# Expert choice by max and find-index instructions, with the gate's matmuls and gelus one block earlier

**Trace summary.** How to read it: one execution, slowest core, us unless ns; L and a number is a source line. 1 busy time by engine, 2 the same in 40 slices (tenths; PEclk the granted TensorE clock), 3 DMA queues, 4 the chain that set the end, 5 groups by cost and what they waited for, 6 DMA issues and landing times.

```text
span 1727.0 us, 40335 instructions
## 1 busy us (share of the span) xinstructions
PE 1515.0 (88%) x16336; PEld 596.7 (35%) x16336; DVE 1472.0 (85%) x1614; ACT 1301.7 (75%) x1463; POOL 145.7 (8%) x159
## 2 busy tenths in 40 slices
PE   4799999997667999899899989998998999899886
PEld 2344454443332333233223323332332333233211
DVE  3677766664457999999899989989998998999898
ACT  1355555553357899799889989997998899799897
POOL 3021212222201000100100010000001000000100
PEclk8999999999898999999999999999999999999999
DMA  9999999995941874478087448718753772676034
GB/s 213 222 253 228 255 257 258 279 269 110 250 89 22 195 183 119 104 193 217 7 196 196 123 92 205 185 37 186 188 144 70 199 181 68 159 188 171 4 98 122
DMA packets 92636, 282.26 MB, mean 163 GB/s; under 512 B 13784, under 2 KB 14112, under 8 KB 90448
## 3 DMA queue, kind: packets, MB, share of 16 engines
q1 hardware_dynamic: 83744, 252.92, 59.5%
q0 software_dynamic: 8752, 27.34, 5.5%
HBM read 179.56 MB, written 100.66 MB: 162 GB/s over the span
## 4 chain that ended last, share of the span: by engine, by line
PE 57%; ACT 20%; issue 10%; DVE 7%; POOL 3%; DMA 3%; SPq 0%; POOLq 0%; DVEq 0%; ACTq 0%; PEldq 0%
PE ps L596 32%; ACT y_buf L708 17%; PE ps L558 7%; PE ps L570 6%; PE ps L435 4%; DVE big_h L947 3%; PE ps L445 2%; DMA big_h<-x 2%; POOL g_scratch L760 2%; POOL gt L771 1%; ACT big_f L699 1%; PE ps L492 1%; PE ps L497 1%; PE ps L509 1%; PE ps L535 1%
## 5 line engine op out<-in xcount | busy, mean ns | idle before, releaser
L708 ACT ACTIVATE y_buf<-ps,w_sel 128x1024 f32<-128x1024 f32 x576 | 621.7, 1113 | 80.3 <-PE ps L596 80.3
L596 PE MATMUL ps<-big_f,w_sel 64*64 64x512 f32 x4608 | 608.4, 618 | 79.4 <-ACT y_buf L708 79.4
L947 DVE SCALAR_TENSOR_TENSOR big_h<-y_buf,gate,big_h 128x2048 f32<-128x2048 f32 x288 | 661.7, 2348 | 1.0
L708 ACT ACTIVATE y_buf<-ps,w_cols 128x1024 f32<-128x1024 f32 x288 | 314.4, 1113 | 74.1 <-PE ps L596 38.8
L596 PE MATMUL ps<-big_f,w_sh 64*64 64x512 f32 x2304 | 306.1, 606 | 32.4 <-ACT y_buf L708 31.6
L947 DVE SCALAR_TENSOR_TENSOR big_h<-y_buf,big_h 128x2048 f32<-128x2048 f32 x144 | 325.1, 2287 | 10.4 <-ACT y_buf L708 8.6
L596 PEld LDWEIGHTS ps<-big_f,w_sel 64*64 64x64 f32 x4608 | 140.5, 134 | 456.2 <-ACT y_buf L708 313.5
L810 DVE CUSTOM_DVE_ANT_0 big_h<-big_h 128x576 f32<-128x576 f32 x256 | 178.0, 755 | 42.7 <-DMA big_h<-x 37.8
L929 DVE SCALAR_TENSOR_TENSOR big_h<-big_h,gt,ps 128x1024 f32<-128x1024 f32 x144 | 183.9, 1277 | 35.5 <-PE ps L558 35.1
L699 ACT ACTIVATE big_f<-ps,gt 128x1024 f32<-128x1024 f32 x144 | 159.5, 1108 | 19.6 <-PE ps L570 19.6
L435 PE MATMUL ps<-big_h,c_by 64*64 64x384 f32 x1536 | 145.4, 510 | 28.5 <-DMA big_h<-x 28.5
(11 more groups left out here) (151 smaller groups left out, 715.6 us busy)
## 6 DMA issues: line engine op xcount, KB each, us to landing
big_h<-x SPq DMA_DIRECT2D x128, 576.0 KB, 9.2
big_h<-x SPq DMA_DIRECT2D x144, 512.0 KB, 7.9
out<-big_h SPq DMA_DIRECT2D x144, 512.0 KB, 6.0
g_all<-g_scratch SPq DMA_DIRECT2D x32, 768.0 KB, 10.9
g_scratch<-g_all POOLq DMA_DIRECT2D x84, 256.0 KB, 8.3
g_scratch<-big_h POOLq DMA_DIRECT2D x12, 256.0 KB, 10.0
w_sel<-p_experts SPq DMA_DIRECT2D x32, 32.5 KB, 1.7
y_buf<-k_ws POOLq DMA_DIRECT2D x1, 512.0 KB, 11.2
```

The source lines that it names most:

```text
L596: i = mm(ps[to, 2 * c + q, :], w[rows, :], big_f[rows, v * PAIR + p * BANK:v * PAIR + (p + 1) * BANK], start=True, stop=True)
L708: a(y_buf[m % YBUFS][:, :, c, :], ps[:, 2 * c:2 * c + 2, :], ACT.Gelu, bias=bias).then_inc(s_gelu, 1)
L947: stt(hv, y_buf[m % YBUFS].rearrange("p q j n -> p q (j n)"), 0.5 if i < SBLOCKS else gate[:, k:k + 1], hv, MUL, ADD)\
```

**Starting point.**

| | before |
|---|---|
| median of 3 runs | 1731.04 us |
| profiled execution: time / span | 1728.67 us / 1727.0 us |
| TensorE matmul busy | 1515.0 us (88%) |
| VectorE busy | 1472.0 us (85%) |
| ScalarE busy | 1301.7 us (75%) |
| chain that ended last | TensorE 57%, ScalarE 20%, issue 10%, VectorE 7% |
| granted TensorE clock, mean | 0.98 |
| one image, from expert load to expert load | (1631.2 - 552.9) / 7 = 154.0 us |
| of it busy, 861 to 1015 us | TensorE 139.70, VectorE 148.69, ScalarE 135.97 us |

**Reference program.**

```python
gf = feats.mean(axis=(2, 3))
h1 = gelu(bn1(gf @ g1_w.T + g1_b))
a  = gelu(h1 @ ca_w1.T + ca_b1) @ ca_w2.T + ca_b2
h1 = h1 * sigmoid(2.0 * a)
h2 = gelu(bn2(h1 @ g2_w.T + g2_b))
scores = h2 @ g3_w.T + g3_b                    # 16 experts
vals, idx = top_k(scores, 4)
wts = softmax(vals / 2.0, axis=1)
out = sum over 2 shared experts of gelu(conv1x1(feats)) / 2
out += sum over the 4 chosen of gelu(conv1x1_e(feats)) * wts[e]
out += residual
```

**Change tried.** The four largest scores and their indices come from two instructions, `max` (the eight largest, sorted) and `max_index`, in place of a comparison of all pairs of scores, a rank and one-hot sums. `febias`, `alpha` and `scale2` are read at column b instead of being copied into `gt` first. All five matmuls of the gate and its gelus stand one block earlier in the programs of TensorE and ScalarE; the gate's steps on VectorE stay behind the same blocks. Three constants, no longer read, are not loaded.

```diff
 # TensorE
-                if i == 14:
+                if i == 13:
                     pe.wait_ge(s_ga, 4 * b + 2)
                     mm(ps[:, 4, 2:3], par["ca2"][:, :], ...)
-                if i == 16:
+                if i == 15:
                     pe.wait_ge(s_ga, 4 * b + 4)
                     mm(ps[:, 4, 8:8 + E], h2_wide[:, :], par["g3"][:, :], ...)
                 conv(m, 1)
-                if i == 12:
+                if i == 11:
                     pe.wait_ge(s_gd, 2 * b + 1)
                     mm(ps[:, 4, 0:1], par["g1"][:, :], gt[:, 0:1], ...)
-                if i == 13:
+                if i == 12:
                     ... ca1
-                if i == 15:
+                if i == 14:
                     pe.wait_ge(s_gd, 2 * b + 2)
                     mm(ps[0:C, 4, 3:4], par["g2"][:, :], gt[:, 4:5], ...)
 # ScalarE
                 gelu(m, 0)
-                if i == 13:
+                if i == 12:
                     ... gelu behind ca1
-                if i == 15:
+                if i == 14:
                     ... gelu behind g2
-                    a(h2_wide[:, :], con["before"][0:C, 0:P], ACT.Identity, bias=gt[0:C, 5:6], scale=0.0)
+                    a(h2_wide[:, :], par["g1"][0:C, :], ACT.Identity, bias=gt[0:C, 5:6], scale=0.0)
                 gelu(m, 1)
-                if i == 12:
+                if i == 11:
                     ... gelu behind g1
 # VectorE
-                    stt(hv, hv, gt[:, 11:12], ps[:, 4:6, :], MUL, ADD).then_inc(s_h, 1)
+                    stt(hv, hv, alpha[:, b:b + 1], ps[:, 4:6, :], MUL, ADD).then_inc(s_h, 1)
...
-                tt_(cmp_a[:, :, :], s_j, s_e, ALU.is_gt)
-                link(tt_(cmp_b[:, :, :], s_j, s_e, ALU.is_equal))
-                link(tt_(cmp_b[:, :, :], cmp_b[:, :, :], con["before"]..., MUL))
-                link(tt_(cmp_a[:, :, :], cmp_a[:, :, :], cmp_b[:, :, :], ADD))
-                link(v.tensor_reduce(rank[:, :], cmp_a[:, :, :], AX.X, ADD))
-                link(tt_(pick[:, :, :], con["slot"]..., over_k(rank[:, :]), ALU.is_equal))
-                link(tt_(picked[:, :, :], pick[:, :, :], over_k(con["index"][:, :]), MUL))
-                link(v.tensor_reduce(idxf[:, :], picked[:, :, :], AX.X, ADD))
-                ts(idx[:, :], idxf[:, :], float(E - 1), None, ALU.min).then_inc(s_idx, 1)
-                link(tt_(picked[:, :, :], pick[:, :, :], over_k(sc[:, :]), MUL))
-                link(v.tensor_reduce(val[:, :], picked[:, :, :], AX.X, ADD))
-                ts(expo[:, :], val[:, :], val[:, 0:1], LOG2E / TEMPERATURE, SUB, MUL).then_inc(s_expo, 1)
+                link(v.max(best[:, :], sc[:, :]))
+                v.max_index(idx[:, :], best[:, :], sc[:, :]).then_inc(s_idx, 1)
+                ts(expo[:, :], best[:, 0:TOPK], best[:, 0:1], LOG2E / TEMPERATURE, SUB, MUL).then_inc(s_expo, 1)
...
-                link(batch_parameters(b + 1))      # three copies into gt
-                fe_weights()
+                if b + 1 < B:
+                    fe_weights(b + 1)
```

More of the change, by code:

```diff
@@ L8 @@
 F32 = mybir.dt.float32
-I32 = mybir.dt.int32
+U32 = mybir.dt.uint32
 ALU = mybir.AluOpType
@@ L57 @@
 CQ = CG // 2
-CHAIN, GATE_CHAIN = 24, 16
+CHAIN, GATE_CHAIN = 24, 7
 GY = 64
@@ L162, in constants @@
     top = (c < C)[:, None]
[L163 to L166, removed]
     named = dict(by=by, bx=bx.reshape(HH, 4 * KR), iy=iy, ix=ix, ws=ws, wx=wx,
-                 grp_top=grp_top, grp_all=same, eye=eye, top=top, before=before, slot=slot,
-                 index=index)
+                 grp_top=grp_top, grp_all=same, eye=eye, top=top)
     return {"k_" + n: np.ascontiguousarray(a, dtype=np.float32) for n, a in named.items()}
@@ L238, in build @@
         con = {name: sb("c_" + name, [P, width]) for name, width in
-               (("ix", W), ("before", E * E), ("slot", TOPK * E), ("index", E))}
+               (("ix", W),)}
         par = {name: sb("w_" + name, [rows, width]) for name, rows, width in
@@ L252, in build @@
         sc = sb("sc", [P, E])
[L253 to L256, removed]
+        best = sb("best", [P, 8])
         expo = sb("expo", [P, TOPK])
@@ L259, in build @@
         gate = sb("gate", [P, TOPK])
-        idxf = sb("idxf", [P, TOPK])
-        idx = sb("idx", [P, TOPK], I32)
+        idx = sb("idx", [P, 8], U32)
         def sharing(shapes):
@@ L269, in build @@
         h2_wide, = sharing([("h2_wide", [C, P])])
-        cmp_a, cmp_b = sharing([("cmp_a", [P, E, E]), ("cmp_b", [P, E, E])])
         w_sel = sb("w_sel", [P, TOPK, E * E // 2])
@@ L699, in behind @@
                     a(big_f[:, v * PAIR:(v + 1) * PAIR].rearrange("p (a n) -> p a n", a=2), ps[:, 6:8, :], ACT.Gelu,
-                      bias=gt[:, 10:11], accum_out=gf_parts[:, v:v + 1]).then_inc(s_feat, 1)
+                      bias=febias[:, b:b + 1], accum_out=gf_parts[:, v:v + 1]).then_inc(s_feat, 1)
             def gelu(m, c):
@@ L722, in _ @@
                     act.wait_ge(s_ga, 4 * b + 3)
-                    a(h2_wide[:, :], con["before"][0:C, 0:P], ACT.Identity, bias=gt[0:C, 5:6], scale=0.0).then_inc(s_ga, 1)
+                    a(h2_wide[:, :], par["g1"][0:C, :], ACT.Identity, bias=gt[0:C, 5:6], scale=0.0).then_inc(s_ga, 1)
                 gelu(m, 1)
-                if i == 12:
+                if i == 11:
                     act.wait_ge(s_mm, 5 * b + 1)
@@ L928, in behind, with fe_weights @@
                     hv = h_q[:, :, pair_cols(b, v)]
-                    stt(hv, hv, gt[:, 11:12], ps[:, 4:6, :], MUL, ADD).then_inc(s_h, 1)
[L931 to L939, removed]
+                    stt(hv, hv, alpha[:, b:b + 1], ps[:, 4:6, :], MUL, ADD).then_inc(s_h, 1)
+            def fe_weights(b):
+                ts(fe_b[:, :], par["fe64"][:, :], scale2[:, b:b + 1], None, MUL).then_inc(s_par, 1)
             def add(m):
@@ L967, in gate_choice @@
                 link(tt_(sc[:, :], ps[:, 4, 8:8 + E], par["g3b"][:, :], ADD))
-                s_j = sc[:, :].rearrange("p (a j) -> p a j", a=1).to_broadcast([P, E, E])
-                s_e = sc[:, :].rearrange("p (e a) -> p e a", a=1).to_broadcast([P, E, E])
-                tt_(cmp_a[:, :, :], s_j, s_e, ALU.is_gt)
-                link(tt_(cmp_b[:, :, :], s_j, s_e, ALU.is_equal))
-                link(tt_(cmp_b[:, :, :], cmp_b[:, :, :], con["before"][:, :].rearrange("p (e j) -> p e j", e=E), MUL))
-                link(tt_(cmp_a[:, :, :], cmp_a[:, :, :], cmp_b[:, :, :], ADD))
-                link(v.tensor_reduce(rank[:, :], cmp_a[:, :, :], AX.X, ADD))
-                over_k = lambda t: t.rearrange("p (a e) -> p a e", a=1).to_broadcast([P, TOPK, E])
-                link(tt_(pick[:, :, :], con["slot"][:, :].rearrange("p (k e) -> p k e", k=TOPK), over_k(rank[:, :]),
-                         ALU.is_equal))
-                link(tt_(picked[:, :, :], pick[:, :, :], over_k(con["index"][:, :]), MUL))
-                link(v.tensor_reduce(idxf[:, :], picked[:, :, :], AX.X, ADD))
-                ts(idx[:, :], idxf[:, :], float(E - 1), None, ALU.min).then_inc(s_idx, 1)
-                link(tt_(picked[:, :, :], pick[:, :, :], over_k(sc[:, :]), MUL))
-                link(v.tensor_reduce(val[:, :], picked[:, :, :], AX.X, ADD))
-                ts(expo[:, :], val[:, :], val[:, 0:1], LOG2E / TEMPERATURE, SUB, MUL).then_inc(s_expo, 1)
+                link(v.max(best[:, :], sc[:, :]))
+                v.max_index(idx[:, :], best[:, :], sc[:, :]).then_inc(s_idx, 1)
+                ts(expo[:, :], best[:, 0:TOPK], best[:, 0:1], LOG2E / TEMPERATURE, SUB, MUL).then_inc(s_expo, 1)
             def gate_weights(b, link):
@@ L991, in gate_weights @@
                 link(ts(gate[:, :], ex[:, :], gt[:, 8:9], None, MUL))
-                link(batch_parameters(b + 1))
-                fe_weights()
-            batch_parameters(0).then_inc(s_gchain, 1)
-            dve.wait_ge(s_gchain, 1)
-            fe_weights()
+                if b + 1 < B:
+                    fe_weights(b + 1)
+            fe_weights(0)
             behind(-1)
@@ L1001, in _ @@
                 if i == 0:
-                    link, n_chain = chained(s_gchain, 1 + b * GATE_CHAIN)
+                    link, n_chain = chained(s_gchain, b * GATE_CHAIN)
                 add(m)
```

**Estimate beforehand.** Away from the gate the TensorE and ScalarE loop was taken to set the pace. Removing 4.3 us of gate waits less 0.9 us given back leaves 3.4 us an image, 27 us for eight: 1731 - 27 = 1704 us, range 1697 to 1715.

**Outcome.** New time over old: 0.9781, so faster.

The changed kernel takes 1692.93 us (median of 4 runs, 1689.43 to 1697.45) against 1730.97 us before: a ratio of 0.9781, 95% interval 0.9762 to 0.9799, 38.0 us less where 27 us were forecast, and 4 us below the low end of the range.

A forecast was written before the change was run, and what follows sets the result against it.

The forecast's parts named there:

- ScalarE waits 4.3 us an image for VectorE, at the gate, and the change takes all of it away: At the gate, three ScalarE waits an image, together 4.3 us, were to go entirely, as VectorE saves 5.5 us.
- 5.5 us of savings on VectorE: At the gate, 3.1 us an image from the shorter choice, plus the wait for ca2 shrinking from 2.8 to about 0.4 us.
- What VectorE saves beyond the 4.3 us brings nothing, since the loop of TensorE and ScalarE then binds: Once ScalarE's wait at the gate is gone, further VectorE savings, the three copies included, were to gain nothing.
- 0.9 us is given back, since the gate's gelu and widening copy no longer run in ScalarE's spare time: At the gate, gelu and widening copy were to push the half-blocks behind them, costing some 0.9 us with handovers.
- The three copies bring nothing: Sparing VectorE the three parameter copies was to gain nothing, as part of its savings beyond ScalarE's wait.
- The strongest way to no gain: TensorE and ScalarE arrive at `g2` before the sigmoid is done: At g2, both stand up to two blocks, 4.7 us; net loss 0.4 us an image, 1734 us; chance of slower 0.03.

**Why the forecast fell short: a second wait, hidden under a slow clock.**

The main cause of the gain is that VectorE reaches the accumulations behind the gate sooner, so that ScalarE, which has only three y buffers for the results of its gelus, no longer stands for them. The choice of the experts takes 0.70 us in place of 3.87 us, and VectorE's wait for matmul `ca2` 0.4 us in place of 2.8 us. With the short choice and the parameters read in place, but without the shift by one block, the kernel took 1700.68 us, with the shift alone 1710.44 us, with all of it 1692.93 us, against 1730.97 us before; 3.1 us of needless work on VectorE behind the short choice brought the time back up to 1706.61 us, though the indices came as early as without it.

An image is 54 blocks, the gate lies in blocks 9 to 16, and a block takes ScalarE 2.40 us when nothing holds it.

- *ScalarE waits 4.3 us an image for VectorE, at the gate, and the change takes all of it away.* Right. The line of that wait, 30.2 us in seven images, is missing after the change. The forecast also counted 5.5 us of savings on VectorE against these 4.3 us, and the two parts do overlap: 3.58 us an image from the short choice (with the parameters in place), 2.50 us from the shift, 4.75 us from all.
- *What VectorE saves beyond the 4.3 us brings nothing, since the loop of TensorE and ScalarE then binds.* This is the step that failed: it put the cost of the gate behind that wait at nothing, and it was 1.16 us an image. Block 18 took 3.56 us before and takes 2.40 us now, and before the change no wait for VectorE is on record there: ScalarE is shown waiting 0.78 and 0.54 us for matmuls. Those matmuls were slow, up to 1109 ns in place of 589, at a granted clock of 0.50, behind a stand of TensorE of 3.85 us. With extra matmuls in the stand the clock stayed at 1.00, but block 18 still took 3.12 us, ScalarE now waited 1.00 us for VectorE, and the time was 1729.31 against 1730.93 us, no difference. Two causes lay one over the other. The slow clock alone would have held the block to 3.56 us, and VectorE alone, which works out the softmax weights of the chosen experts there, to 3.12 us; taking away the first gives 0.44 us, and the other 0.72 us come only once VectorE is no longer waited for either. A list of waits names the last releaser alone; the wait beneath it shows only when that one is gone.
- *0.9 us is given back, since the gate's gelu and widening copy no longer run in ScalarE's spare time.* Too large, by 0.48 us an image, and not for that reason. Blocks 14 to 16 became 3.91 us shorter, so of the 4.33 us of waits there (3.82, 0.35 and 0.16) 0.42 us came back. The gelu and the copy had not run in spare time: without the waits, these three blocks were 0.53 us over their pace before and are 0.95 us over it now. What is new in the 0.95 us is ScalarE's wait of 0.54 us for matmul `g2`.
- *The three copies bring nothing.* Right for the kernel before: without them alone it took 1731.08 us. But only because the slow clock was the last releaser in block 18; with the clock held up as well, the block went from 3.12 to 2.81 us.
- *The strongest way to no gain: TensorE and ScalarE arrive at `g2` before the sigmoid is done.* It happened on ScalarE, and cost that 0.54 us an image, not 4.7 us.
- Not foreseen: block 26, where the next image's features begin, takes 3.04 in place of 2.73 us. With the short choice without the shift, with the shift alone and with the extra matmuls the same 0.31 us appears at block 29 instead. No run shows its cause.

So per image: 4.33 - 0.42 + 1.16 - 0.31 = 4.76 us, where 4.3 - 0.9 = 3.4 us were forecast. Of the difference 0.85 us are block 18 less block 26, and 0.48 us the smaller loss in blocks 14 to 16. That eight times 4.76 us is exactly the difference of the medians, 38.04 us, is in part luck. In the profiled executions, which differ by 32.9 us, the first image gained only 3.3 us, and the first gelu came 3.7 us later. That moment, the end of the first stage, lay between 470.9 and 475.4 us in the profiled executions of all eight kernels, so some microseconds of any single time are not the change's.

The Trainium skill, page "Perfetto Trace Analysis", section "Identifying the Most-Contended Engine", says to work first on the engine with the highest occupancy, and not to go by matmul busy time for TensorE. By busy time VectorE is the highest in this case's trace (148.29 of 153.60 us of an image; ScalarE 135.97), and work taken from it paid, but by its place: 3.17 us less in the choice, ahead of the accumulations that ScalarE waits for, brought 30 us in eight images (the copies gone with it), and three copies less by themselves brought nothing.

**What to carry to other kernels.**

A short serial piece on an engine that feeds buffers back costs what the buffers cannot bridge. Once the waiting engine has used up its buffers, the next small piece of work on the feeding engine shows as well (here 5.53 us for two blocks of 4.81 us, however long the first stand was). So follow the waiting engine's pace block by block until it is back at its own rate, and count every slow block, whoever is named as the releaser. Where matmuls behind a stand run at half clock, ask what would have come last without that; holding the clock up alone brought nothing here (1729.31 against 1730.93 us). Two edits that take away the same stand do not add up (3.58 and 2.50 us an image, together 4.75).

**What the runs showed of the hardware.**

Behind a stand of TensorE of 3.85 us the first eight matmuls still took 589 to 641 ns at a granted clock of 1.00; the sixteen behind them took 997 to 1109 ns, at 0.50 from 1018.0 to 1021.3 us. With the shift alone, a stand of 1.4 us in every image was followed by a clock of 0.50 in three images and by 1.00 in five. Extra matmuls of 2.78 us in the stand of 3.85 us kept the clock at 1.00 in every image behind the first. On 128 x 16 float32 the eight-largest instruction took 0.18 us and the find-index 0.09 + 0.17 us, each less than one comparison of all pairs on 128 x 256 (0.42 to 0.43 us).
